# A decoder layer on one core: the local attention's output product moved into the front pipeline, DVE's split in two parts, and another order of the cross attention's rounds

**Trace summary.** The page is one execution under the profiler, slowest core; times in us unless marked ns, Lnnn a source line. Parts: engine busy times, 40 slices in busy tenths (PEclk is TensorE's granted clock), DMA queues, the critical chain, the costliest instruction groups (busy, mean ns, idle before and its releaser), DMA issues.

```text
span 1039.3 us, 20125 instructions
## 1 busy us (share of the span) xinstructions
PE 876.7 (84%) x7356; PEld 657.7 (63%) x7356; DVE 659.8 (63%) x1203; ACT 585.4 (56%) x853; POOL 366.5 (35%) x629
## 2 busy tenths in 40 slices
PE   4679999799998688888873189999999999999990
PEld 2233333333333366666652189999999999999990
DVE  3666665776535467776744966676767576767633
ACT  1356787466785235555540255656566665757533
POOL 3454343554223124333300232434344434343321
PEclk9999999999999769999995589999999999999995
DMA  9321221131201000000003457575766666676515
GB/s 271 62 46 37 41 45 34 37 57 37 42 17 31 16 1 2 21 2 21 1 22 106 164 213 228 173 232 189 227 197 220 204 200 219 189 234 179 155 22 172
DMA packets 87735, 113.41 MB, mean 109 GB/s; under 512 B 57963, under 2 KB 77112, under 8 KB 78840
## 3 DMA queue, kind: packets, MB, share of 16 engines
q1 hardware_dynamic: 78840, 100.52, 31.3%
q0 software_dynamic: 8832, 12.06, 6.4%
HBM read 87.53 MB, written 12.45 MB: 96 GB/s over the span
## 4 chain that ended last, share of the span: by engine, by line
PE 70%; ACT 10%; DVE 9%; issue 5%; DMA 4%; POOL 1%; SPq 1%; ACTq 0%; DVEq 0%; POOLq 0%
PE PS L1601 12%; PE PS L1603 12%; PE PS L1602 12%; PE PS L1419 6%; PE PS L1351 5%; ACT PF L660 3%; PE PS L1396 3%; PE PS L1505 3%; PE PS L1466 2%; PE PS L1390 2%; ACT CPT L682 2%; PE PS L1538 2%; PE PS L1515 2%; PE PS L1371 2%; PE PS L1426 1%
## 5 line engine op out<-in xcount | busy, mean ns | idle before, releaser
L1601 PE MATMUL PS<-XH,WH 128*128 128x256 f32 x736 | 212.1, 288 | 1.7 <-DVE XL L1244 1.4
L660 ACT ACTIVATE PF<-PS 128x1024 f32<-128x1024 f32 x190 | 185.1, 1024 | 44.6 <-PE PS L1396 44.5
L1603 PE MATMUL PS<-XH,WL 128*128 128x256 f32 x736 | 210.0, 285 | 0.0
L1602 PE MATMUL PS<-XL,WH 128*128 128x256 f32 x736 | 209.9, 285 | 0.0
L1240 DVE TENSOR_TENSOR WL<-RAWW,WH 128x2048 fp32r<-128x2048 f32 x69 | 157.8, 2288 | 28.3 <-ACT WH L765 28.3
L1601 PEld LDWEIGHTS PS<-XH,WH 128*128 128x128 f32 x736 | 142.9, 194 | 2.3 <-DVE XL L1244 1.8
L1602 PEld LDWEIGHTS PS<-XL,WH 128*128 128x128 f32 x736 | 143.1, 194 | 0.0
L1603 PEld LDWEIGHTS PS<-XH,WL 128*128 128x128 f32 x736 | 142.9, 194 | 0.0
L765 ACT CAST WH<-RAWW 128x2048 fp32r<-128x2048 f32 x69 | 131.3, 1903 | 16.6 <-DMA RAWW<-in_experts 16.6
L612 POOL DMA_INDIRECT YA<-EO,NOW x46 | 91.6, 1992 | 129.0 <-DMA YA<-EO,NOW 69.6
L776 ACT ACTIVATE SG<-PS 128x512 f32<-128x512 f32 x92 | 55.1, 598 | 117.2 <-PE PS L1603 116.2
(11 more groups left out here) (205 smaller groups left out, 1508.6 us busy)
## 6 DMA issues: line engine op xcount, KB each, us to landing
RAWW<-in_experts SPq DMA_DIRECT2D x69, 1024.0 KB, 5.0
XD<-X SPq DMA_DIRECT2D x4, 512.0 KB, 3.0
YA<-X SPq DMA_DIRECT2D x4, 512.0 KB, 5.3
X<-YA SPq DMA_DIRECT2D x8, 256.0 KB, 4.9
out<-X SPq DMA_DIRECT2D x8, 256.0 KB, 2.1
X<-in_x SPq DMA_DIRECT2D x1, 1024.0 KB, 8.3
hide<-in_hides SPq DMA_DIRECT2D x1, 800.0 KB, 5.2
X<-in_x SPq DMA_DIRECT2D x1, 768.0 KB, 7.1
```

The lines of the kernel that those rows point to most:

```text
L660: act.activation(PF[:, n % GSLOTS], ps_s[:, n % GBANKS].rearrange("p e n -> p (e n)"), ACT.Exp, scale=SCALE).then_inc(s_gexp, 1)
L1601: pe.matmul(into, hs, hm, start=start, stop=False, skip_group_check=True)
L1602: pe.matmul(into, hs, lm, start=False, stop=False, skip_group_check=True)
L1603: return pe.matmul(into, ls, hm, start=False, stop=stop, skip_group_check=True)
```

**Old kernel.**

| what | value |
|---|---|
| time, median of 3 | 1039.85 us (1037.06 to 1042.66) |
| the profiled execution, its span | 1041.13 us, 1039.3 us |
| PE busy | 876.7 us (84%) |
| DVE busy | 659.8 us (63%) |
| ACT busy | 585.4 us (56%) |
| POOL busy | 366.5 us (35%) |
| PE in the chain of work that ended last | 70% |
| granted TensorE clock, mean | 0.939 of full speed |

**Reference program.**

```python
x = x + global_latent_attn(rmsnorm(x), ...)      # 16 heads of 16, 4 of keys
x = x + local_gqa_attn(rmsnorm(x), ..., wo)      # softmax(q k) v, window 64, then @ wo
x = layernorm(x)                                 # over 256
x = x + cross(x, context) @ Wo + bo              # 16 heads, 77 keys
x = layernorm(x)
logits = x @ router_w.T                          # 8 experts, two for each row
x = layernorm(x + experts(x, logits))
```

**Patch.** The local output product of tiles 0 to 14 (turn of `OA`, copy to `AT`, product, sum into `X`, statistics) goes from the rounds into the steps `t + 4` of the front pipeline, at eighths 4 to 7, in the banks 6 and 7 (`ps_x`, `ps_w`) which the other chores of the steps use; tile 15 stays in rounds 0 and 1. `split` on DVE is cut into `rotated` (rotation, root, values) and `split` (16 bit halves), with `rotated` at eighth 7 for the global attention where both were at 8, and at 5 ahead of 6 for the local one. The context's projection comes one step earlier. In a round the router's product belongs to tile `i - 6`, the order of the chores changes on PE, ACT and DVE, and the mixed product is written to bank 7 and no longer to bank 3, one of the four banks of the scores. There is one round more.

```diff
@@ -84,7 +84,7 @@
-QUERY, SCORE, PROBS, MIX, ROUTE = 1, 2, 3, 4, 5
+QUERY, SCORE, PROBS, MIX, ROUTE, LOGITS = 1, 2, 3, 4, 5, 6
...
@@ -382,10 +382,9 @@
         ps_cpt = PS[0:CL, 4:6, :].rearrange("k a n -> k (a n)")
         ps_cv = PS[:, 6, :]
         ps_ct = PS[:, 6, :].rearrange("p (h g v) -> p h g v", h=HG, g=G)
-        ps_xm, ps_oxt, ps_at, ps_rt = (PS[:, a, b:b + D].rearrange("p (c n) -> p c n", c=DC)
-                                       for a, b in ((0, 0), (2, 0), (7, 0), (7, D)))
-        ps_cq, ps_cwo = PS[:, 1, 0:D], PS[:, 3, 0:D]
-        ps_wo = PS[:, 7, 0:D]
+        ps_xm, ps_oxt, ps_rt = (PS[:, a, b:b + D].rearrange("p (c n) -> p c n", c=DC)
+                                for a, b in ((0, 0), (2, 0), (7, D)))
+        ps_cq, ps_cwo = PS[:, 1, 0:D], PS[:, 7, 0:D]
         ps_lg = PS[:, 7, 0:E]
         expert_no = small_sb[:, 8:16]
         block_rows = small_sb[:, 2 * CH:AT_BLOCK]
...
@@ -577,9 +576,11 @@
                 pool.wait_ge(s_xs, t + 1)
                 pool.tensor_tensor(X[:, t, :], XS[:, t % 3, :], BO[:], ALU.add).then_inc(s_xbo, 1)
 
-            for i in range(NT + ROUTE):
+            roots(0, 0)
+            for i in range(NT + LOGITS):
+                if i + 1 < NT:
+                    roots(0, i + 1)
                 if i < NT:
-                    roots(0, i)
                     output_bias(i)
                 if 0 <= i - MIX < NT:
                     roots(1, i - MIX)
...
@@ -730,24 +731,25 @@
                     act.wait_ge(s_cpt, 2 * (t - 1))
                 act.activation(CPX[:, t % 2], CLG[:, t % 2], ACT.Exp).then_inc(s_cexp, 1)
 
-            for i in range(NT + ROUTE):
+            guesses(0, 0)
+            for i in range(NT + LOGITS):
                 at = lambda late: 0 <= i - late < NT
                 if at(PROBS):
                     probs_out(i - PROBS, 0)
-                if at(0):
-                    guesses(0, i)
+                if i + 1 < NT:
+                    guesses(0, i + 1)
                 if at(QUERY):
                     rows_out(i - QUERY)
                 if at(PROBS):
                     probs_out(i - PROBS, 1)
                 if at(ROUTE):
                     routed_out(i - ROUTE)
+                if at(MIX):
+                    mixed_out(i - MIX)
+                if at(PROBS):
+                    heads_out(i - PROBS)
                 if at(QUERY):
                     queries(i - QUERY)
-                if at(PROBS):
-                    heads_out(i - PROBS)
-                if at(MIX):
-                    mixed_out(i - MIX)
                 if at(SCORE):
                     exponential(i - SCORE)
                 if at(MIX):
...
@@ -892,6 +894,10 @@
                     dve.wait_ge(s_gpv, LAST_UNIT[1, t - RING + 1] + 1)
                 dve.tensor_scalar(VF[l][:, t % RING if l else t, :, 0:HD], RAW[:, l, a, QKH * HD:QKV].rearrange("p (g d) -> p g d", g=G),
                                   rn[:, l, a, QKH:QKH + 1], None, ALU.mult).then_inc(s_vf[l], 1)
+
+            def split(l, t):
+                a = t % 2
+
                 q = RN[:, l, a, 0:D].rearrange("p (h d) -> p h d", h=H)
                 k = RN[:, l, a, D:QKH * HD].rearrange("p (g d) -> p g d", g=G)
                 k4 = KS[:, l, a].rearrange("p g (r c) d -> p g r c d", c=2)
...
@@ -940,14 +946,40 @@
                 dve.tensor_tensor(into.rearrange("p (g h d) -> p h g d", g=G, h=HG), ps_t[:, j % 2, :, :, 0:HD],
                                   OD[:, j % 2].to_broadcast([P, HG, G, HD]), ALU.mult).then_inc(s_gnorm, 1)
 
+            def heads_in(t):
+
+                dve.wait_ge(s_at, t + 1)
+                if t >= 2:
+                    dve.wait_ge(s_wo, t - 1)
+                dve.tensor_copy(AT[:, t % 2], ps_x).then_inc(s_ate, 1)
+
+            def statistics_of(n, t):
+
+                dve.bn_stats(ST[:, t, :], X[:, t, :]).then_inc(s_stat2[n], 1)
+                dve.wait_ge(s_stat2[n], t + 1)
+                dve.bn_aggr(MV[:, t, :], ST[:, t, :]).then_inc(s_var[n], 1)
+
+            def attended(t):
+
+                dve.wait_ge(s_wo, t + 1)
+                dve.wait_ge(s_x0a, t + 1)
+                dve.tensor_tensor(X[:, t, :], X[:, t, :], ps_w, ALU.add).then_inc(s_x1, 1)
+                dve.wait_ge(s_x1, t + 1)
+                statistics_of(0, t)
+
+            def context_constants():
+
+                dve.wait_ge(s_cload, NCLOAD)
+                dve.memset(VX[:, :, HD + 1:VC32], 0.0)
+                dve.memset(VX[:, :, HD:HD + 1], 1.0)
+                dve.tensor_scalar(MF[:], MF[:], FMAX, None, ALU.mult)
+
             def context():
 
                 dve.wait_ge(s_cload, NCLOAD)
                 dve.wait_ge(s_ckv, 1)
                 for o in range(DC):
                     last = dve.tensor_scalar(KB[:, o, :], PS[:, 6, o * NB * CL:(o + 1) * NB * CL], xb[:, 1, o:o + 1], None, ALU.add)
-                dve.memset(VX[:, :, HD + 1:VC32], 0.0)
-                dve.memset(VX[:, :, HD:HD + 1], 1.0)
                 for b in range(NB):
                     last = dve.tensor_tensor(VX[:, b * H:(b + 1) * H, 0:HD], PS[0:CL, 7, b * D:(b + 1) * D].rearrange("k (h d) -> k h d", h=H),
                                              BV[:].rearrange("k (h d) -> k h d", h=H), ALU.add)
...
@@ -1001,33 +1032,22 @@
                 if k == 5 and is_tile(s - AFTER):
                     residual(s - AFTER)
                     square_sum(1, s - AFTER)
+                if k == 5 and is_tile(s - AFTER - 1):
+                    rotated(1, s - AFTER - 1)
                 if k == 6 and is_tile(s - AFTER - 1):
                     split(1, s - AFTER - 1)
                 if k == 7 and is_tile(s - AFTER):
                     rows_out(1, s - AFTER)
-                if k == 3 and s == NT + AFTER + 1:
+                if m in FRONT[7]:
+                    rotated(0, FRONT[7][m])
+                if k == 5 and 0 <= s - LOCAL - 1 < NT - 1:
+                    heads_in(s - LOCAL - 1)
+                if k == 7 and 0 <= s - LOCAL - 1 < NT - 1:
+                    attended(s - LOCAL - 1)
+                if k == 1 and s == 1:
+                    context_constants()
+                if k == 3 and s == NT + AFTER:
                     context()
-            dve.wait_ge(s_x0a, NT)
-
...
             def rows(t):
 
...
@@ -1085,23 +1105,23 @@
                 dve.wait_ge(s_rl, t + 1)
                 dve.tensor_copy(LG[:, t, :], ps_lg).then_inc(s_rle, 1)
 
-            for i in range(NT + ROUTE):
+            for i in range(NT + LOGITS):
                 at = lambda late: 0 <= i - late < NT
-                if at(0):
-                    heads_in(i)
                 if at(SCORE):
                     masked(i - SCORE)
+                if at(LOGITS):
+                    logits(i - LOGITS)
                 if at(ROUTE):
                     kept(i - ROUTE)
-                if at(0):
-                    attended(i)
                 if at(SCORE):
                     maximum(i - SCORE)
                     below_maximum(i - SCORE)
                 if at(0):
                     rows(i)
-                if at(ROUTE):
-                    logits(i - ROUTE)
+                if i == 0:
+                    heads_in(NT - 1)
+                if i == 1:
+                    attended(NT - 1)
                 if at(PROBS):
                     heads_divided(i - PROBS)
                 if at(MIX):
...
@@ -1333,6 +1354,8 @@
 
                 pe.wait_ge(s_hate, t + 1)
                 pe.wait_ge(s_res, t + 1)
+                if t >= LOCAL:
+                    pe.wait_ge(s_ate, t - LOCAL + 1)
                 turned(X1[:, t % 2, :], ps_x, s_xt[1])
 
             def project(l, t):
...
@@ -1347,6 +1370,8 @@
                 if l == 1:
                     pe.wait_ge(s_raw[0], min(t + AFTER + AHEAD + 1, NT))
                     pe.wait_ge(s_res, t + 1)
+                    if t >= LOCAL:
+                        pe.wait_ge(s_x1, t - LOCAL + 1)
                 for c in range(DC):
                     last = pe.matmul(ps_p, XT[:, l, t % 2, c, :], W[l][:, c, :], start=(c == 0), stop=(c == DC - 1))
                 last.then_inc(s_proj[l], 1)
...
@@ -1370,6 +1395,28 @@
                 for c in range(DC):
                     last = pe.matmul(ps_w, AT0[:, t % 2, c, :], WO[0][:, c, :], start=(c == 0), stop=(c == DC - 1))
                 last.then_inc(s_wo0, 1)
+
+            def heads1_turn(t):
+
+                pe.wait_ge(s_gnorm, TILE_NO[1, t] + 1)
+                pe.wait_ge(s_hate, min(t + LOCAL + 1, NT))
+                pe.wait_ge(s_xte[1], min(t + LOCAL, NT))
+                if t:
+                    pe.wait_ge(s_ate, t)
+                if t == NT - LOCAL:
+                    pe.wait_ge(s_ckb, 1)
+                turned(OA[:, t, :], ps_x, s_at)
+
+            def heads1_product(t):
+
+                pe.wait_ge(s_ate, t + 1)
+                pe.wait_ge(s_res, min(t + LOCAL + 1, NT))
+                pe.wait_ge(s_raw[1], min(t + LOCAL, NT))
+                if t:
```

(76 more changed lines are left out.)

**Predicted.** TensorE was taken as the front's limit (97.5 of 104 us busy), and busy 21.3 of 26 us in the cross attention. From 1039.9 us, 33 less in the rounds plus 14 in the front gave about 1021 us, range 1008 to 1036.

**Effect.** New time over old: 0.9725, so faster.

The changed kernel takes 1011.8 us (median of 4 runs, 1008.39 to 1013.86) against 1040.2 us before (median of 4 as well); the ratio is 0.9725, with a 95% interval of 0.9685 to 0.9765. That is 28.4 us less, inside the range of 1008 to 1036 us and 9 us under the forecast of 1021 us.

A forecast was written before the change was run, and what follows sets the result against it.

The forecast's parts named there:

- the last rounds: End of the cross attention's rounds: predicted to gain 2 us, offset by 2 us for one round more.
- the full rounds: Cross attention: 1.5 us of work and 0.5 us of waiting off each round, 24 us in twelve.
- The front's cost: Front pipeline: 1.5 us of added TensorE work per tile, up to 18 us for twelve tiles; charged as 14 us.
- The last stretch: Last steps of the front: three tiles' added 1.5 us each fall where TensorE waits for the last local tiles.
- The earlier rotation on DVE: Front pipeline: DVE's earlier rotation may give back a little of the added cost; no separate size given.
- The start-up: First rounds: no turn, copy, product, sum, statistics, root chain per first tile; 9 us less, though TensorE's clock may stay low.
- the two waits: Cross attention rounds: TensorE waited 0.88 us for copied probabilities, 0.39 us for the mixed sum; 0.5 us of waiting removed.
- The additional round: End of the cross attention: the one round more was predicted to cost 2 us.
- The forecast's worst case: Front: 1.5 us shared-bank stalls in 15 steps, full 22 us of work, no start-up gain; about 1060 us.

**Why the prediction was nearly right, and what it mis-sized.**

The main cause of the 28.4 us is the new order of the chores in the cross attention's rounds, together with a bank of its own for the mixed product: in each round TensorE stood behind three of ScalarE's copies and DVE's mixed sum (0.88, 0.26, 0.34 and 0.39 us), and now stands behind one copy and DVE's subtraction of the mask (0.66 and 0.51 us). With the local output product in the front, but order and bank of the rounds as before, the kernel took 1029.9 us; with both new it takes 1011.8. So 18.1 us of the gain come with order and bank, and 9 to 10 us with the move (1029.9 us against 1039.0 for the kernel before in the same set of runs, or 1040.2 in that of the changed kernel). The order without the bank gave 1019.4 us, the bank without the order 1023.4 us. Most of what the forecast of 1021 us missed lies in two terms, the last rounds (8 us) and the full rounds (4 us).

**The front's cost, forecast as 14 us: 15.3 measured.** The forecast charged up to 1.5 us of TensorE for each of twelve tiles where its list is full, and held three tiles in the last steps to be free. In the eight steps with a full list a tile costs 1.1 us, not 1.5, and leaving out half of the moved work gave back half of that. In four steps in between (to tiles 8 to 11) the cost swings between -0.7 and +1.2 us, and leaving out half of the work gave nothing back; three of these steps hold waits for DVE's sum out of the shared bank (1.18, 1.18 and 0.36 us), and the -0.7 us go with a granted clock of 0.90 before and 1.00 after. The last stretch, held to be free, costs 5.0 us: 3.2 of them lie between the copied rows of the last local tile and its split, with the context's projection moved ahead of its rotation (putting it back took 1.4 us off the stretch), and 2.5 between its scores and the first turn of the rounds, where the trace has the product, sum and statistics of tile 14 and matmuls at the lower clock; between split and scores it is 0.9 us less. The forecast was right in sum by luck, by two errors against each other. The earlier rotation on DVE, which was to give back a little, gives nothing: with the split in one piece the stretch up to tile 15 took 289.70 us, with it cut 289.81.

**The start-up, forecast as 9 us less: 10.2 measured.** The mechanism held: statistics of the first tiles are ready, and the chain of turn, copy, product, sum, statistics and root for each tile is gone. The clock stayed low there, as the forecast allowed (0.62 of full speed before, 0.68 after). With the move alone it was even 14.5 us less (16.9 us for 31.4), at a clock of 0.90.

**A full round, forecast as 2.0 us less (1.5 of work and 0.5 of waiting), 24 us in twelve: 2.39 us and 27.7 measured.** The split of it was wrong. Removing the work alone shortens the round from 10.93 to 9.86 us, 1.07 and not 1.5, since the turn of OA had filled the wait for the mixed sum: the scores start 1.64 us after the mixed product with it and 1.63 without. The order alone then gives 0.65 us and the bank alone 0.68; with both the round is 8.54 us, so order and bank give 1.3 us and not 0.5. Of that 0.7 us is time in which TensorE stood (1.89 to 1.17 us) and 0.6 us is busy time of the same matmuls (7.97 to 7.37), as groups that follow each other without a wait overlap in the trace. The forecast saw the two waits, of 0.88 and 0.39 us, but left out those of 0.26 us for the router's rows and of 0.34 us for the values' copy, and the two that the new round has, 0.51 us for the subtraction of the mask and 0.66 us for the copied probabilities. The bank gives its 0.67 us in one place: it brings the scores from 1.63 to 0.96 us behind the mixed product.

**The last rounds, forecast as 2 us gained and 2 us lost: 7.8 us gained.** This is the step that failed. The additional round was charged as if it added its time. But with it the router product of a tile is deferred by a round, so that it no longer stands between two turns. Before, the last rounds did the turn of X, a copy, the router product, and only then the turn of the mixed heads, another copy and the mixed product. In the trace of before (start, duration, instruction, idle before):

```profile
545.72 1.91 PE L1538 MATMUL PS<-WX,OXT 128*128 128x256 f32 x4
...
550.94 0.57 PE L1318 MATMUL PS<-identF,X 128*128 128x128 f32 x2 [3.31 <-DVE X L1080]
551.97 1.02 PE L1553 MATMUL PS<-RW,RT 128*128 128x8 f32 x4 [0.46 <-ACT RT L724]
552.85 0.67 PE L1318 MATMUL PS<-identF,OX 128*128 128x128 f32 x2
553.98 2.07 PE L1538 MATMUL PS<-WX,OXT 128*128 128x256 f32 x4 [0.46 <-ACT OXT L717]
```

In the changed kernel both turns stand side by side, and the mixed product follows at once:

```profile
518.42 1.03 PE L1578 MATMUL PS<-WX,OXT 128*128 128x256 f32 x4
...
522.75 0.44 PE L1339 MATMUL PS<-identF,X 128*128 128x128 f32 x2 [2.11 <-DVE X L1100]
523.02 0.38 PE L1339 MATMUL PS<-identF,OX 128*128 128x128 f32 x2
523.92 1.70 PE L1578 MATMUL PS<-WX,OXT 128*128 128x256 f32 x4 [0.52 <-ACT OXT L718]
```

From the turn of X to the mixed product it was 3.04 us and is 1.17; between the last two mixed products it was 8.26 us (545.72 to 553.98) and is 5.50 (518.42 to 523.92). The other 0.9 us of this is the clock: the mixed product at its start takes 1.91 us before and 1.03 after. In the kernel with the context's projection back in the last step, whose rounds are those of the changed one, it takes 1.91 us again, and the two mixed products are 6.39 us apart, the same 1.87 us less than before. The three rounds ahead of that, which had no local chores even before, gain as well, since they have the same copies to wait for: from the scores of round 16 to the values of round 18 it was 26.1 us and is 21.8. With the old order in the rounds the whole stretch takes 43.5 to 44.0 us, as before the change, whatever was moved or put in bank 7. With the new one it takes 35.8 to 37.4 us in five kernels; at nearly the clock of before (0.83 for 0.81) it is 37.1. So the order gives about 6.4 of the 7.8 us, and the rest goes with the clock. The deferral was not tried apart from the other changes of order; that it is the part that counts is read from the rows above.

**The forecast's worst case** was a stall of 1.5 us in each step on the shared bank, behind DVE's sum. Over the front, the changed kernel's projection stood 3.3 us in all for that sum, in four of its 13 steps, the longest 1.2 us; a turn stood 1.9 us in all, in two waits, for DVE's copy out of the other shared bank. In the other steps the bank was free in time.

**The bank.** The Trainium skill, in "PSUM — Partial Sum Buffer", section "PSUM bank collisions raise a hardware error", tells authors to guard PSUM by bank and quadrant, or simply by bank, and not by address. By that rule scores in banks 0 to 3 have to wait for the reading of a mixed product in bank 3 (here they would have to by address too, as they write its columns), and they do: 0.39 us before, 0.61 with the bank alone put back. With a bank that the scores don't write, the wait is gone. No run breaks the rule, so the traces show what keeping to the rule costs, and not what breaking it does.

**What to carry to other kernels.**

When an in-order engine is the limit of two stages, moving work from one to the other is worth little by itself (here 1.1 us paid in a full step for 1.07 us gained in a round); look for the waits that its order and its shared banks make, and put independent short work behind each copy that it waits for. Look at what a removed piece of work had been filling: its time comes back as a wait (here 0.39 us became 0.61) unless the order changes too. Price the last rounds of a pipeline by their own chain of turns, copies and products, not by the length of its full rounds; they follow another path.

**What was not expected of the hardware.**

- **The start-up's clock.** In the first rounds of the kernel before, the granted clock is the lower of TensorE's two levels (1.2 GHz) much of the time: a mean of 0.58 to 0.67 of full speed from 355 to 386 us. It was 1.00 from 345 to 355 us, with the engine busy for 7.2 of 10 us, and fell in the next 10 us, with the engine busy for 5.4. In the changed kernel it is 0.71 and 0.66, and only with the move alone 0.94 and 0.86:

```profile
369.00:378.00 9.00, 5.18 (x50) 4.25 (x54) 6.21 (x9) 3.08 (x9) 3.23 (x13) 0.94 0.00 0
378.00:386.00 8.00, 6.21 (x74) 5.12 (x66) 4.64 (x4) 4.78 (x10) 3.20 (x8) 0.86 0.01 2
```

  That kernel's start-up took 16.9 us, the changed one's 21.1; in three more kernels with the changed one's rounds it took 20.2 to 22.2 us, at a mean clock of 0.58 to 0.75. The same query product lasts 2.1 us at the lower level and 1.1 us at the upper one. What kept the clock up there wasn't found, and one trace can't tell chance from cause. The Trainium skill, in "TensorE: Matmul & The Clock Gate", section "What's actually happening", says that the throttled state is the default and that activity releases it. The later rounds agree, with a granted clock of 1.00 where TensorE is busy for 7.37 of 8.54 us.
- **The clock of the last rounds.** Between the last two mixed products the granted clock is 0.71 before and 1.00 in the changed kernel, and over a longer stretch of the last rounds (before, then changed):

```profile
535.00:561.00 26.00, 14.90 (x89) 10.51 (x87) 6.03 (x18) 6.54 (x15) 2.94 (x15) 0.70 0.03 10
...
510.00:530.00 20.00, 11.28 (x90) 8.48 (x88) 6.19 (x19) 6.37 (x15) 2.91 (x15) 0.86 0.01 4
```

  Part of a gain read from such a stretch is the clock's, and it differs between kernels whose rounds are the same.
- **A recorded duration is not a price.** The moved turn and product are on record with 1.5 us; they cost a full step 1.1 us, and TensorE's busy time in such a step grew by as much (17.83 to 18.91 us), since their records overlap those of their neighbours.
